# Token ranks of a routing step: two TensorE products over sums along the tiles, in place of nine shifted products

### What is the reference?

```python
def _L0_xattn_ref(decoder_states, encoder_states, step, mlp_weight, mlp_bias):
    enc_proj = encoder_states @ w_enc
    dec_proj = decoder_states @ w_dec
    return dec_proj[:, :, None] + enc_proj[:, None, :] + mlp_bias[0]

def _L0_ffn_ref(x, gate_w, expert_w):
    scores = jnp.einsum('bsh,eh->bse', x, gate_w)
    chosen = jnp.argmax(scores, axis=-1)
    onehot = jax.nn.one_hot(chosen, gate_w.shape[0], dtype=x.dtype)
    expert_out = jnp.einsum('bsh,efh->bsef', x, expert_w)
    return x + jnp.einsum('bsef,bse->bsf', expert_out, onehot)

x = x + _L0_xattn_ref(_layernorm(x), ctx_1024, 0, L0_xattn_mlp_weight, L0_xattn_mlp_bias)
x = x + _L0_ffn_ref(_layernorm(x), L0_ffn_gate_w, L0_ffn_expert_w)
```

### What does the change do?

The onehot stands in a buffer padded with eight zero tiles before it and one behind. Before, product k (k = 1 to 8) took the onehot shifted by k tiles times a matrix of ones, and all added up in PSUM. Now DVE adds the onehot to itself shifted by one tile, that sum to itself shifted by two, and that one to itself shifted by four, which gives the sum over the eight tiles before; one product with the matrix of ones takes it, beside the one with the triangular matrix. The buffers of the sums are cleared once at the start.

```diff
@@ rank_tokens, TensorE
-                pe.wait_ge(route, at(ROUTE, s, "onehot"))
+                pe.wait_ge(route, at(ROUTE, s, "sums8"))
                 if s > 0:
                     pe.wait_ge(route, at(ROUTE, s - 1, "counts"))
                 pe.wait_ge(enc, at(ENC, s, "col"))
-                for k in range(TS + 1):
-                    last = nc.tensor.matmul(ps_rank.rearrange("p t e -> p (t e)"),
-                                            (ones_b if k else before_b)[:, :],
-                                            onehot_pad[:, TS - k:2 * TS + 1 - k, :].rearrange("p t e -> p (t e)"),
-                                            start=(k == 0), stop=(k == TS))
+                ranks = ps_rank.rearrange("p t e -> p (t e)")
+                nc.tensor.matmul(ranks, before_b[:, :], onehot_pad[:, TS:, :].rearrange("p t e -> p (t e)"),
+                                 start=True, stop=False)
+                last = nc.tensor.matmul(ranks, ones_b[:, :], sums8[:, :, :].rearrange("p t e -> p (t e)"),
+                                        start=False, stop=True)
                 last.then_inc(ranked, 1)
@@ start of the program, DVE
+            for sums in (sums2, sums4, sums8):
+                nc.vector.memset(sums[:, :, :], 0.0)
@@ choose, DVE
                 tt(onehot, key[:, :, :], best_key[:, :].unsqueeze(2).to_broadcast([P, TS, E]),
                    ALU.is_equal).then_inc(route, 1)
+                routed(s, "onehot")
+                tt(sums2[:, TS:2 * TS, :], onehot, onehot_pad[:, TS - 1:2 * TS - 1, :], ALU.add).then_inc(route, 1)
+                routed(s, "sums2")
+                tt(sums4[:, TS:2 * TS, :], sums2[:, TS:2 * TS, :], sums2[:, TS - 2:2 * TS - 2, :], ALU.add)\
+                    .then_inc(route, 1)
+                routed(s, "sums4")
+                tt(sums8[:, 1:TS + 1, :], sums4[:, TS:2 * TS, :], sums4[:, TS - 4:2 * TS - 4, :], ALU.add)\
+                    .then_inc(route, 1)
```

More of the change, by code:

```diff
@@ L93 @@
 SPLIT = ["hi", "rest", "mid", "lo", "cleared"]
-ROUTE = ["best", "is_best", "payload", "key", "best_key", "onehot", "rank", "mean_diff", "rank_own", "counts",
+ROUTE = ["best", "is_best", "payload", "key", "best_key", "onehot",
+         "sums2", "sums4", "sums8", "rank", "mean_diff", "rank_own", "counts",
          "mean_sum", "entry_f", "mean_product", "entry", "var"]
@@ L167, in build @@
         onehot = onehot_pad[:, TS:2 * TS, :]
+        sums2 = sb("sums2", [P, 2 * TS + 1, E], BF16)
+        sums4 = sb("sums4", [P, 2 * TS + 1, E], BF16)
+        sums8 = sb("sums8", [P, TS + 1, E], BF16)
         counts = sb("counts", [P, E], FP32)
```

### What did one profiled run look like?

One profiled execution on the slowest core, in us unless ns is written; L12 is line 12 of the kernel. 1 busy time (PEld: TensorE's weight loads), 2 busy tenths in 40 slices (PEclk: granted clock), 3 DMA queues, 4 the chain that ended last, 5 costly groups with the idle time before them and its releaser, 6 DMA issues.

```text
span 645.3 us, 14505 instructions
## 1 busy us (share of the span) xinstructions
PE 566.6 (88%) x3870; PEld 293.6 (45%) x3870; DVE 473.3 (73%) x1438; ACT 343.8 (53%) x671; POOL 423.4 (66%) x404
## 2 busy tenths in 40 slices
PE   4621636999999999999999999999999979999993
PEld 2200213455555555555555555555555545555551
DVE  4250599878787878787878787878787958786761
ACT  1030877555555555555545555555555646666640
POOL 4431564767777777777777777777777777657331
PEclk9555556999999999999999999999999989999997
DMA  7999877687888888889898898886826464433110
GB/s 301 370 307 378 325 286 226 170 288 206 289 239 288 233 269 260 270 254 289 233 275 241 265 265 241 248 300 213 244 86 184 85 181 168 128 121 123 64 81 12
DMA packets 59114, 145.29 MB, mean 225 GB/s; under 512 B 32796, under 2 KB 33180, under 8 KB 49824
## 3 DMA queue, kind: packets, MB, share of 16 engines
q0 software_dynamic: 25776, 67.54, 34.2%
q10 hardware_dynamic: 8064, 58.72, 27.6%
q1 hardware_dynamic: 25200, 18.11, 9.7%
HBM read 112.42 MB, written 35.83 MB: 230 GB/s over the span
## 4 chain that ended last, share of the span: by engine, by line
PE 73%; DMA 9%; DVE 7%; issue 4%; POOL 3%; ACT 1%; SPq 1%; POOLq 0%; ACTq 0%; DVEq 0%
PE ps_mm L710 49%; PE ps_lnT L689 8%; PE ps_e L588 5%; PE ps_bcast L681 4%; DMA xb<-in_x,meta 4%; PE ps_x L618 4%; DMA c_in<-in_ctxT 3%; DVE w_all L825 2%; POOL queue L422 2%; DMA x_in<-in_xT 2%; DMA queue<-payload,entry 1%; PE ps_rows L672 1%; PE ps_route L658 1%; PE ps_x L626 1%; DVE res L1062 1%
## 5 line engine op out<-in xcount | busy, mean ns | idle before, releaser
L710 PE MATMUL ps_mm<-w_all,hiT 128*128 x1080 | 322.9, 381 | 0.0
L710 PE MATMUL ps_mm<-w_all,loT 128*128 x540 | 205.0, 380 | 0.0
L432 POOL DMA_INDIRECT xb<-in_x,meta x136 | 145.5, 1070 | 70.4 <-issue 31.9
L422 POOL DMA_INDIRECT queue<-payload,entry x128 | 134.4, 1050 | 78.9 <-DVE payload L942 44.8
L536 ACT ACTIVATE hiT<-ps_lnT 128x512 f16<-128x512 f32 x135 | 80.6, 597 | 186.6 <-PE ps_lnT L689 186.6
L438 POOL DMA_INDIRECT out<-res,meta x135 | 136.4, 1010 | 64.3 <-issue 35.4
L1062 DVE SCALAR_TENSOR_TENSOR res<-ps_mm,pick_scale,xb 128x512 f32<-128x512 f32 x135 | 101.3, 751 | 91.3 <-PE ps_mm L710 89.3
L710 PEld LDWEIGHTS ps_mm<-w_all,hiT 128*128 128x128 f16 x1080 | 99.8, 98 | 126.4 <-issue 25.4
L506 ACT ACTIVATE junk<-xb,meta 128x512 bf16<-128x512 f32 x136 | 97.0, 713 | 23.3 <-DMA xb<-in_x,meta 22.7
L528 ACT ACTIVATE ln<-xb,ln_bias,rstd 128x512 f32<-128x512 f32 x135 | 108.3, 803 | 0.0
L1048 DVE SCALAR_TENSOR_TENSOR xb<-xb,delta,ps_bcast 128x512 f32<-128x512 f32 x136 | 100.4, 738 | 6.0 <-PE ps_bcast L681 5.9
(11 more groups left out here) (113 smaller groups left out, 445.2 us busy)
## 6 DMA issues: line engine op xcount, KB each, us to landing
c_in<-in_ctxT ACTq DMA_DIRECT2D x28, 1024.0 KB, 7.3
x_in<-in_xT ACTq DMA_DIRECT2D x28, 1024.0 KB, 8.6
w_all<-in_w_T SPq DMA_DIRECT2D x8, 1024.0 KB, 18.6
c_in<-in_ctxT SPq DMA_DIRECT2D x4, 1024.0 KB, 13.6
x_in<-in_xT SPq DMA_DIRECT2D x4, 1024.0 KB, 13.5
meta<-queue SPq DMA_DIRECT2D x136, 3.0 KB
xb<-in_x,meta POOLq DMA_INDIRECT x136, 6.5
out<-res,meta POOLq DMA_INDIRECT x135
```

What stands on the lines that cost most here:

```text
L422: pool.indirect_dma_start(queue, bass.IndirectOffsetOnAxis(ap=entry[:, j:j + 1], axis=0), payload[:, s * TS + j, :], None, bounds_check=en ...
L432: pool.indirect_dma_start(xb[:, n % X_BUFS, :], None, x_rows, bass.IndirectOffsetOnAxis(ap=meta[:, n, 0:1].bitcast(U32), axis=0), bounds_c ...
L710: last = nc.tensor.matmul(ps_mm[:, n % 2, :], lhs[:, n % 2, xs], w[:, bass.ds(e, 1), here].rearrange("p a h -> p (a h)"), start=(k == 0), ...
```

### What were the times without the change?

| | |
|---|---|
| time, median of 3 (us) | 641.61 (641.60 to 644.48) |
| profiled execution: time / span (us) | 647.24 / 645.3 |
| PE busy | 566.6 us, 88% |
| PE weight loads | 293.6 us, 45% |
| DVE busy | 473.3 us, 73% |
| ACT busy | 343.8 us, 53% |
| POOL busy | 423.4 us, 66% |
| chain that ended last | PE 73%, DMA 9%, DVE 7%, issue 4%, POOL 3% |
| PE busy from 240 to 340 us | 99.38 us, granted clock 1.00 |
| PE busy from 0 to 80 us | 32.18 us, granted clock 0.60 |

### Did it help?

The edit hardly moved the run time (-0.29%).

| | before | after |
|---|---|---|
| time, median of 20 runs of each (us) | 643.06 | 641.38 |
| ratio to before, 95% interval | | 0.9971 (0.9958 to 0.9983) |
| profiled execution: time / span (us) | 647.24 / 645.3 | 640.94 / 639.0 |

The kernel is 0.3% faster: 1.9 us by the ratio, between 1.1 and 2.7 us by its interval. The two spans differ by 6.3 us. That is more than the change gives: two single executions also differ in how long loads and gathers took, and what the change did has to be read stretch by stretch.

The account below looks back on a forecast made before the run. TensorE was taken to set the pace between 115 and 500 us. From 641.6 us, 2.8 less for saved products and 1.5 more for additions around 80 us, 110 us and at the last step gave 640.3 us, range 637.8 to 643.0.

Parts of the forecast that it names:

- Seven products are worth 0.25 us a step, in eleven steps: Steps 4 to 14, where TensorE paces: nine rank products cost 0.29 us, two remain; 11 x 0.25 = 2.8 us less.
- The additions take 0.75 us a step and fit in mid-kernel: Mid-kernel on DVE: three dependent additions, about 0.25 us each, fit narrowly into 0.89 us idle before the tile's product.
- At routing step 2, around 80 us, the additions are paid in full: Around 80 us, chain through DVE's choice of experts while weights are split: the additions add 0.75 us.
- At routing step 3, around 110 us, the additions are paid less 0.55 us that the saved products give back: Around 110 us, chain through DVE's choice of experts: 0.75 us more, less about 0.55 us of products at lower clock.
- At the last routing step, 0.55 us lost through a late residual that holds a gather: Last step: DVE has 0.21 us to spare before the residual, which frees a gather's buffer; 0.55 us more, TensorE's gain lost.
- the saved products hiding in gaps of TensorE: Mid-kernel: nothing gained while DVE's 1.5 us at the ends stay, 643.1 us; slower by over 0.5% had chance 0.12.

### Why was the prediction right, and which step failed?

The prediction was 0.2% faster, 640.3 us from 641.6, in a range from 637.8 to 643.0. Measured were 641.38 us, and 0.29% faster than the kernel before in the same runs. **The main cause is the seven products that TensorE no longer does while it sets the pace**: the tile that holds the ranks went from 4.21 to 3.98 us in all eleven steps from 4 to 14, 2.5 us. With the new form in these steps alone the kernel measured ratios of 0.9964 (0.9940 to 0.9988) and, on another chip, 0.9979 (0.9964 to 0.9994).

- **Seven products are worth 0.25 us a step, in eleven steps: right, a little too high.** It was 0.229 us, 2.5 us in eleven steps instead of 2.8. The estimate gave the two products that remain 2/9 of the nine products' 0.29 us, which is 0.06 us and leaves 0.23; it then took 0.25 all the same. The share was right, and most of the error is this slip. Seven products of 72 columns at a granted clock of 1.00 (2.4 GHz) in 0.229 us are 32.7 ns each. The Trainium skill, page "TensorE: Matmul & The Clock Gate", section "Wait — 56ns, not 53.3ns?", gives columns over 2.4 GHz plus about 2.5 ns for products back to back; the estimate by it is 32.5 ns, and the trace agrees.

- **The additions take 0.75 us a step and fit in mid-kernel: right in the outcome, with the size too low and the wrong limit.** They cost DVE 0.68 to 0.78 us in four of the eleven steps and about 0.96 us in the other seven, where a cast behind them had to wait for GpSimd: of 0.89 us of idle time before the residual (DVE's last instruction of a tile) nothing was left there. With the additions kept and the nine products put back, the tile with the ranks stayed at 4.21 us all the same. And the 0.89 us was not what they had to fit into: with the additions taken twice each such residual came 0.4 us late, the next tile made it up, and TensorE kept its pace. In this kernel the bank that the residual reads is needed again only two tiles later. For small instructions the Trainium skill, page "VectorE: DVE Perf Modes", section "The TRN2 errata", says that operations on SBUF pay a fixed latency each, so many small tiles pay it many times. The rows agree: an addition of 128x64 takes 0.19 us, and an operation of the same kind and types on 128x512, eight times the elements, 0.69 us.

- **At routing step 2, around 80 us, the additions are paid in full: right.** The first weight split starts 2.15 us after the choice of experts begins instead of 1.47: 0.68 us in all five traces with additions there.

- **At routing step 3, around 110 us, the additions are paid less 0.55 us that the saved products give back: the giving back failed.** From the choice to the first residual it was 8.67 and 8.66 us in two traces of the old form, 9.18, 9.39, 9.40 and 9.82 us in the four with additions and two products: 0.5 to 1.15 us more, not 0.2. With the additions and nine products it was 8.94 us, so no help by the fewer products shows. The chain after shows why: the step's products are no longer in it; behind the additions it runs on over DVE's mixing and its low part, which the products don't shorten. A third trace of the old form had 7.49 us, so this stretch also moves by a microsecond by itself, and the size of this cost stays open.

- **At the last routing step, 0.55 us lost through a late residual that holds a gather: this step failed.** The residual did come 0.67 us late, but GpSimd wasn't waiting for it. It waited 0.4 us longer for the step's queue entries, and the gather that TensorE waits for next was issued at the same distance all the same: 20.5 us after the residual of tile 93 in four traces with the additions, 20.6 in the three without. The 0.4 us came back by luck: with the additions one of GpSimd's scatters began 0.04 us ahead of a DVE instruction instead of 0.08 us behind it, and took 1.01 instead of 1.49 us. TensorE then waited 2.0 to 2.3 us for that gather where it had waited 3.3 to 3.4, and resumed 0.4 to 0.9 us sooner in four traces. In a fifth, with the additions twice in steps 4 to 14, the scatter was long and the gather issued at 20.9 us, and TensorE resumed 0.1 to 0.2 us sooner. So no trace shows a cost of this step.

By these stretches the whole change is worth -2.5 + 0.7 + 0.5 to 1.15 - 0.4 to 0.9 us, which is between 1.1 and 2.2 us less; the two measurements gave 1.9 and 1.5 us less. The errors of the prediction nearly cancel, which is luck: a gain 0.3 us too high, step 3 too cheap, and a cost at the end that wasn't there. What the ends cost together stays loose: the new form there alone measured 0.5 to 3.9 us more, while the whole change ran level with the kernel that has the new form in the middle alone (641.63 us both). About 0.5 to 1.2 us agrees with both. That the last step gives time is read from traces and not separated in the measured times.

The way in which the prediction saw the kernel ending slower, the saved products hiding in gaps of TensorE, is excluded: without the waits for gathers, tiles 0 to 93 take 375.1 us in every trace with nine products in steps 4 to 14 and 372.6 in every trace with two, but for one at 372.25, whose first tile was 0.36 us shorter.

### What carries over to other kernels?

An instruction saved on the engine that sets the pace is worth its issue spacing, here 33 ns, times the steps in which that engine does set it; work moved in exchange was free in those same steps, so look for its price in the stretches where the other engine leads. Idle time ahead of one instruction is not the slack of its engine: ask which buffer the late result holds, and when the next engine wants it. When a gain is 0.3%, compare stretches between fixed events of several traces; the spans of two single executions differed by 6.3 us where the change made 1.9.

### What did the runs show of the hardware?

Behind the wait for the last gathers TensorE's clock differs from execution to execution, and this moves the time as much as the change does. Busy time by stretch of the kernel before; columns are the stretch in us, its length, busy time of PE, PE weight loads, DVE, ACT and POOL, granted clock, DMA share and GB/s.

```profile
522.00:525.00 3.00, 2.38 (x8) 1.45 (x9) 0.80 (x2) 1.79 (x5) 2.18 (x3) 0.50 0.79 239
```

The same view of the kernel with the new form in steps 4 to 14, in its second measurement.

```profile
516.00:519.00 3.00, 2.16 (x11) 1.13 (x11) 1.25 (x2) 2.25 (x6) 2.38 (x3) 0.87 0.86 253
519.00:522.00 3.00, 3.00 (x10) 1.28 (x9) 1.29 (x3) 0.54 (x1) 2.16 (x3) 0.56 0.64 219
522.00:530.00 8.00, 7.95 (x46) 4.45 (x46) 5.54 (x10) 5.50 (x12) 6.14 (x6) 1.00 0.52 170
```

In the kernel before, the clock was at its lower level (0.50, 1.2 GHz) when TensorE came back after 3.40 us of idling. In the other it came back at full clock after 3.31 us and fell after that. In the kernel after it stayed at 1.00 throughout, after 1.95 us. From the first transpose behind the wait to the residual of that tile it was 3.50 us in the two traces in which the clock held, and 4.83, 5.16, 5.18, 5.18, 5.19 and 6.32 us in the six in which it fell: 1.3 to 2.8 us. The wait alone doesn't decide it, since after 2.32 us the clock held and after 1.99 us, in another trace of the kernel after, it fell. Cut at these events, the 6.3 us between the two spans at the head are 0.5 us ahead of the first residual, 2.5 us for the products, 0.7 us of waits for gathers between tiles 0 and 93, 0.9 us from there to the end of the long wait, and 1.6 us behind it, 1.3 of them in the tile where the clock fell.

DVE and GpSimd also hold each other up. GpSimd's `DMA_INDIRECT`, the issue of a gather, scatter or store, takes 0.97 to 1.05 us by itself. In the eight traces, from 120 us on, 107 of these issues began while DVE's `oh` (128x512, bf16, 0.69 us) had at least 0.2 us to go: 105 lasted longer by that rest less 0.11 to 0.14 us, and only the two that began within 0.01 us of it did not. None of the 196 during which `oh` began was held up in this way: they took at most 0.05 us longer than usual. In the other direction DVE's cast of 128x8 (line 877 after) took 0.41 us instead of 0.18 in 44 steps of the eight traces and 0.28 in one, and in all 45 it ended within 0.01 us of the end of an issue of GpSimd that was running when it began. Where the running issue had begun less than 0.55 us ahead of the cast, the cast took 0.17 to 0.22 us. So the additions, by moving the cast 0.7 us later, put it under the end of a scatter's issue, and the order of one scatter and `oh` decided what the last step cost GpSimd.
